# The tail of a six-layer windowed transformer: a new order of work on TensorE, ScalarE and VectorE

### What does this kernel compute?

```python
x = hidden_states                     # (8, 512, 128)
xn = layernorm(x)
s = chunked_attention(xn)             # 8 heads of 16, chunks of 12 tokens, soft cap, @ Wpost
y = xn
for i in range(6):                    # 16 heads of 64, windows of 32 tokens
    qkv = shift(y) @ Wqkv[i]          # shift: the upper 64 features come from the token before
    q, k = rotary(l2norm(q) * qs), rotary(l2norm(k) * ks)
    y = softmax(q @ k[own and last window] * 8 + mask) @ v @ Wo[i] + y
    h = layernorm(shift(y)) * g + b
    a, gate = split(h @ W1[i] + b1)
    y = (a * gelu(gate)) @ W2[i] + b2 + y
return x + s * silu(y)
```

### Which lines change?

The three lists of the tail are written in another order; no operation is added, removed or altered.

```diff
@@ tensor: (lag, step), called as step(NU + lag) @@
         for lag, step in ((0, variance), (0, score_masks), (0, window_scores), (0, turn_weights), (0, up_gates), (0, turn_queries),
-                          (0, up_values), (0, turn_keys), (0, window_values), (0, last_back), (1, score_masks), (1, window_scores),
-                          (1, down_projection), (1, out_projection), (1, turn_weights), (1, centre), (2, variance),
-                          (1, window_values), (2, turn_weights), (2, up_gates), (2, up_values), (2, window_values),
-                          (2, last_back), (3, out_projection), (3, down_projection), (3, centre), (4, variance),
+                          (0, up_values), (0, turn_keys), (0, window_values), (1, down_projection), (1, score_masks),
+                          (1, window_scores), (1, out_projection), (1, turn_weights), (1, centre),
+                          (1, window_values), (2, variance), (2, turn_weights), (2, up_gates), (2, window_values),
+                          (2, up_values), (0, last_back), (2, last_back), (3, out_projection), (3, down_projection), (3, centre), (4, variance),
                           (4, up_gates), (4, up_values), (5, down_projection), (4, last_back), (6, last_back)):
@@ scalar @@
         b = NT - 3
+        attention_out(act, NU)
         squared_features(act, b)
-        gate_exponential(act, b - 1)
         turned_keys(act, NU - 2)
         inverse_deviation(act, b)
-        attention_out(act, NU)
         inverse_norms(act, NU - 1)
         nc.scalar.preload_act_table_set(GELU)
         weights_copied(act, NU)
@@
         gates(act, b, NU)
         turned_keys(act, NU - 1)
         nc.scalar.preload_act_table_set(LN_EXP)
+        attention_out(act, NU + 1)
         exponentials_of(act, NU)
-        attention_out(act, NU + 1)
+        gate_exponential(act, b - 1)
         exponentials_of(act, NU + 1)
+        weights_copied(act, NU + 1)
         squared_features(act, b + 1)
-        weights_copied(act, NU + 1)
+        attention_out(act, NU + 2)
+        inverse_deviation(act, b + 1)
+        weights_copied(act, NU + 2)
         gate_exponential(act, b)
-        inverse_deviation(act, b + 1)
-        attention_out(act, NU + 2)
-        weights_copied(act, NU + 2)
         nc.scalar.preload_act_table_set(GELU)
         attention_out(act, NU + 3)
         gates(act, b + 1, NU + 2)
@@ vector @@
         b = NT - 3
         normalised(dve, b)
         maxima(dve, NU)
-        gated_output(dve, b - 1)
         differences(dve, NU)
         gated_up(dve, b)
-        maxima(dve, NU + 1)
+        fed_forward(dve, b)
         sums(dve, NU)
         inverse_sums(dve, NU)
+        maxima(dve, NU + 1)
         differences(dve, NU + 1)
-        fed_forward(dve, b)
         attended(dve, b + 1)
         sums(dve, NU + 1)
         inverse_sums(dve, NU + 1)
-        residual(dve, b - 1)
+        gated_output(dve, b - 1)
         normalised(dve, b + 1)
         gated_output(dve, b)
         gated_up(dve, b + 1)
+        residual(dve, b - 1)
         attended(dve, b + 2)
         residual(dve, b)
         fed_forward(dve, b + 1)
```

### Where does the old version spend its time?

One profiled execution on the slowest core, in us unless ns is written; L12 is line 12 of the kernel. 1 busy time (PEld: TensorE's weight loads), 2 busy tenths in 40 slices (PEclk: granted clock), 3 DMA queues, 4 the chain that ended last, 5 costly groups with the idle time before them and its releaser, 6 DMA issues.

```text
span 452.8 us, 21599 instructions; the slowest of 8 cores (446.0 to 452.8 us)
## 1 busy us (share of the span) xinstructions
PE 422.5 (93%) x8946; PEld 356.1 (79%) x8946; DVE 384.1 (85%) x696; ACT 364.3 (80%) x786; POOL 328.1 (72%) x312
## 2 busy tenths in 40 slices
PE   1897999999999999999999998999999999998884
PEld 1565788888888887888888887788887888887773
DVE  4858898988898988988988899988998998987553
ACT  3557798898988879988898997979989877987464
POOL 2857998858978957977968886967987965766100
PEclk9998999999999999999999999999999999999895
DMA  6855322343431344431344531254431132431000
GB/s 175 282 138 146 101 72 78 101 125 109 127 106 41 99 123 116 125 104 41 96 114 112 141 102 39 77 146 109 129 106 39 49 86 59 127 103 44 2 11 15
DMA packets 34472, 44.34 MB, mean 98 GB/s; under 512 B 6268, under 2 KB 22216, under 8 KB 34376
## 3 DMA queue, kind: packets, MB, share of 16 engines
q1 hardware_dynamic: 34376, 42.96, 34.0%
HBM read 18.39 MB, written 0.56 MB: 42 GB/s over the span
## 4 chain that ended last, share of the span: by engine, by line
PE 67%; ACT 17%; DVE 9%; issue 4%; DMA 1%; POOL 1%; SPq 0%; DVEq 0%; ACTq 0%; POOLq 0%
PE ps L320 11%; PE ps L614 9%; PE ps L355 9%; PE ps L308 6%; PE ps L334 5%; PE ps L310 5%; PE ps L309 5%; PE ps L364 5%; DVE rprod L1161 3%; PE ps L510 3%; ACT L894 3%; ACT L886 3%; ACT sq L853 2%; PE ps L639 2%; PE ps L533 2%
## 5 line engine op out<-in xcount | busy, mean ns | idle before, releaser
L1161 DVE TENSOR_TENSOR rprod<-ps,tab 128x1024 f32<-128x1024 f32 x96 | 117.0, 1219 | 11.8 <-PE ps L310 7.9
L1291 POOL TENSOR_TENSOR qs<-rprod 128x512 f32<-128x512 f32 x96 | 122.1, 1288 | 0.0
L1327 POOL TENSOR_TENSOR pr<-pr,rinv 128x512 f32<-128x512 f32 x48 | 50.1, 1044 | 89.4 <-DVE rinv L1099 89.4
L1307 POOL TENSOR_TENSOR qs<-qs,rr 128x512 f32<-128x512 f32 x96 | 98.2, 1044 | 6.1 <-ACT rr L774 5.9
L308 PE MATMUL ps<-wh,xl 128*128 128x512 f32 x144 | 66.8, 464 | 4.6 <-DVE xl L1148 2.4
L320 PE MATMUL ps<-con,qs 128*128 128x128 f32 x384 | 59.1, 278 | 0.3 <-POOL qs L1307 0.3
L1104 DVE TENSOR_REDUCE ssq<-sq 128x16 f32<-128x1024 f32 x48 | 58.2, 1213 | 0.7
L310 PE MATMUL ps<-wh,xh 128*128 128x512 f32 x144 | 58.2, 404 | 0.0
L309 PE MATMUL ps<-wl,xh 128*128 128x512 f32 x144 | 58.2, 404 | 0.0
L355 PE MATMUL ps<-pt,vsh 64*64 64x32 f32 x768 | 48.9, 222 | 1.1 <-DVE pr L1085 1.1
L614 PE MATMUL ps<-oT,wo 128*128 128x128 f32 x384 | 48.0, 279 | 0.4 <-ACT oT L708 0.4
(11 more groups left out here) (137 smaller groups left out, 1079.4 us busy)
## 6 DMA issues: line engine op xcount, KB each, us to landing
raw<-in_Wqkv SPq DMA_DIRECT2D x36, 256.0 KB, 3.1
vsh<-vnat SPq DMA_DIRECT2D x48, 192.0 KB
vnx<-vnat SPq DMA_DIRECT2D x96, 64.0 KB
wo<-in_Wo SPq DMA_DIRECT2D x6, 512.0 KB, 4.2
vsx<-vnat SPq DMA_DIRECT2D x48, 64.0 KB
vsx<-vnat SPq DMA_DIRECT2D x84, 32.0 KB
vsh<-vnat SPq DMA_DIRECT2D x36, 64.0 KB
w<-in_W SPq DMA_DIRECT2D x6, 341.0 KB, 3.2
```

The lines of the kernel that those rows point to most:

```text
L1161: return nc.vector.tensor_tensor(prod[:, :, j, :].rearrange("p c (h d) -> p c h d", d=DH), ps[:, bank, :].rearrange("p (h d) -> p h d", d= ...
L1291: nc.gpsimd.tensor_tensor(qs[:, u % 2, j].rearrange("p (h s d) -> p h s d", s=2, d=HALF), prod[:, 0, j].rearrange("p (h s d) -> p h s d", ...
L1307: nc.gpsimd.tensor_tensor(q3, q3, rr[:, 8 * j:8 * j + 8].unsqueeze(2).broadcast_to([P, 8, DH]), ALU.mult).then_inc(ts["normed"], 1)
```

### How fast was the old version?

| | |
|---|---|
| median of 3 runs | 452.84 us (450.53 to 455.97) |
| profiled execution | 454.58 us, its span 452.8 us (core 3, the slowest; the others 446.0 to 449.1) |
| TensorE busy | 422.5 us, 93% |
| VectorE, ScalarE, GpSimd busy | 85%, 80%, 72% |
| share of the chain that ended last | PE 67%, ACT 17%, DVE 9%, issue 4% |
| granted clock of TensorE, mean | 0.982 of full speed |

### What was expected?

The prediction took the kernel after the last projection as one dependent chain through TensorE, ScalarE and VectorE. From 452.84 us, 3.5 off and 2.5 on, net 1.0 gained, gave 451.8 us, range 449.2 to 454.8.

### Faster or slower?

Slower: a run takes 0.52% more time than it did.

| | before | after |
|---|---|---|
| median of 20 runs | 453.11 us (450.53 to 476.08) | 455.01 us (453.72 to 494.46) |
| ratio to before | 1 | 1.0052, 95% interval 1.003 to 1.0074 |
| profiled execution, its span | 454.58, 452.8 us | 454.49, 452.7 us |
| spans of the eight cores in it | 446.0 to 452.8 us | 448.9 to 452.7 us |
| mean core span over the runs | 448.5 us | 451.0 us |

The kernel became slower by half a per cent. Runs in which one die showed a lower granted clock than usual are left out of all ratios and mean core spans. The slowest core alone hides it in the two profiles (452.8 against 452.7 us), because what comes before the tail differs by several microseconds from core to core; the mean over the cores shows it, 2.5 us.

A forecast was written before the change was run, and what follows sets the result against it.

The forecast's parts named there:

- The down projection moves into the wait for the heads' copy: Before the last unit's masks: output projection 2.6 us sooner, 1.48 for the down projection, some 1.1 for the earlier copy.
- The clock stays up in the first stretch: At block 22's output projection: shorter idle may keep the clock up, 16 matmuls 2.05 instead of 3.07 us, another 1.0 us.
- The values of the last units gain about 3.5 us in all: At the last units' values, after block 22's output projection: about 3.5 us sooner, most of it then given back.
- the sum: Over the tail: 3.5 us off, 2.5 on, net 1.0 us gained of 452.84; all else stays.
- Block 21's transpose back now stands ahead of block 23's output projection: Block 23's output projection waits for gates, gx, block 20's residual and the transpose, some 2.5 us after the oT copy.
- The strongest way to the other side: New idle before block 23's output projection drops the clock, first stretch keeps its low clock: 454.4 us.

### Why was the prediction wrong?

The slowdown (ratio 1.0052, interval 1.003 to 1.0074; mean core span, that is the mean over the eight cores and the runs, 448.5 to 451.0 us) has two main causes, two waits that the new order puts on TensorE:

- *The hold.* VectorE's residual of block 20 moved behind block 22's gx; the transpose back of block 21 waits for that residual; block 23's output projection stands behind the transpose. In the new order, moving the transpose behind the output projection took the mean core span from 451.0 to 448.55 us. In the old order, moving that one residual, and nothing else, took it from 448.56 to 451.65 us and the ratio to 1.0068.
- *The late normalising.* VectorE now does block 20's output gating ahead of block 22's normalising, and block 22's up projection waits 1.72 us. In the new order, putting the gating behind the normalising left 0.93 us of that wait and took the mean core span from 451.0 to 448.7 us. It was not tried in the old order.

Either move alone brings the kernel level with the one before (ratios 0.9992, interval 0.996 to 1.0024, and 1.0014, 0.9981 to 1.0047), and both together bring it to 445.9 us and a ratio of 0.9927 (0.9902 to 0.9951). So each wait is as large as the whole loss, and what they hide is a gain of 2.6 us. Behind both waits TensorE's clock falls on some cores, which makes each dearer.

Point by point, with times into the tail counted on each core from VectorE's add of block 21:

- *The down projection moves into the wait for the heads' copy, and block 22's output projection comes 2.6 us sooner.* Right in kind. It starts 10.8 to 10.9 us into the tail instead of 13.7 where the clock had fallen, 2.9 us sooner; on the cores at full clock it was 12.9, and there the gain is 2.05 us.
- *The clock stays up in the first stretch, another 1.0 us.* It did, on every core, but before the change it had fallen there on three of eight only. The granted clock of 0.65 was read on one core, the slowest, and taken for all. Against that core the two gains together did reach the forecast at block 22's add (after 12.9 us, as on every core of the new order, instead of 16.8).
- *The values of the last units gain about 3.5 us in all.* This is the step that failed. At the full clock unit 46's heads are copied 3.0 us sooner (15.2 instead of 18.15 us into the tail), but the copy of unit 47's heads, from which the rest was counted, starts 20.1 us into the tail (core 0 after) instead of 21.3 (core 1 before), 1.2 us sooner. What was lost lies in block 22's feed-forward, which the sum left out as unchanged and whose first up projection stands ahead of unit 47's values: the 2.05 us at block 22's add shrink to 0.5 at its normalising. The variance now stands behind unit 46's values, the deviation behind the heads' copy, and block 20's gating ahead of the normalising on VectorE. The gating, for which the sum had no term, costs 0.83 us there (the inverse deviation is ready at 428.26, the normalising, L1041, begins at 429.09). Putting it behind the normalising brought 0.8 us directly and 2.4 us in the mean core span.
- *Block 21's transpose back now stands ahead of block 23's output projection and holds it for 2.5 us behind the copy.* It stood there before, too; new is that the residual it waits for comes late on VectorE. The wait was right and its size nearly: at the full clock the output projection started 2.8 us behind the copy's start in the new order and 0.6 in the old, 2.2 us. With the gain at 1.2 instead of 3.5, the sum is not 1.0 us gained but about 1 us lost, which is what the one core after that kept its clock shows: block 23's add after 24.9 us, against 24.0 before. The heads' copy and the output projection, core 0 after (its tail begins at 412.45), then core 1 before (at 411.58):

```profile
432.52 0.58 ACT L708 COPY oT<-ps 128x512 f32<-128x512 f32 x1 [1.65 <-PE ps L355]
435.32 2.01 PE L614 MATMUL ps<-oT,wo 128*128 128x128 f32 x16
```

```profile
432.85 0.59 ACT L708 COPY oT<-ps 128x512 f32<-128x512 f32 x1 [0.67 <-PE ps L355]
433.49 2.05 PE L614 MATMUL ps<-oT,wo 128*128 128x128 f32 x16 [0.45 <-ACT oT L708]
```

- *The strongest way to the other side: the idle ahead of block 23's output projection drops the clock, while the first stretch keeps its low clock, 454.4 us.* A fall of the clock came about, but not where it was put, and the first stretch kept the full clock. The clock fell first at another idle, 1.72 us ahead of block 22's up projection, for which the prediction had no term. Seven of eight cores ran the second part of that projection at half rate, 1.65 instead of 0.93 us, and block 23's output projection after it in 3.3 to 3.6 instead of 2.0. With ten matmuls whose result nobody reads put into the gap all eight kept 0.93, but four then lost the clock in the hold, and the kernel gained only 0.65 us of mean core span.
- *451.8 us.* The measured median was 455.01, outside 449.2 to 454.8. Block 23's add on the cores whose clock fell comes 26.8 to 28.2 us into the tail, up to 3.2 us behind the 24.9 of the core that kept it. On the mean of the eight cores it comes after 27.2 us instead of 24.7; of these 2.5 us about 0.9 is the order, as read at the full clock, and by estimate the other 1.5 the clock, which the sum had as a gain of 1.0.

What the variance behind unit 46's values costs by itself was not tried, nor was the new order of ScalarE's list.

The clock's behaviour has a rule in the Trainium skill, "TensorE: Matmul & The Clock Gate", Part 1: a monitor gates the clock to 1.2 or 2.4 GHz by how busy TensorE has been lately. The stretches here agree: 0.50 behind the idle, 1.00 where matmuls filled it.

### What carries over to other kernels?

When a list is reordered, follow each moved operation to the one that waits for it on another engine, and then to what stands behind that one in its own list: here a residual of 0.29 us held sixteen matmuls for 2.2 us. Add up the chain from the new lists engine by engine up to the next shared point, and don't carry a gain at one point on to the end; a gain of 2.05 us at block 22's add was 0.5 at its normalising. For a time set by the slowest of eight cores, read the clock and the stage's length on all eight before pricing a clock effect from one.

### What did the runs show of the hardware?

- The granted clock fell behind idles as short as 0.93 us, and not on all cores under the same list: behind the same idle of 1.72 us three cores ran the next six matmuls in 1.65 us and five in 0.93. In the two kernels with the idle of 0.93 us it fell there on one core of eight in one and on none in the other. How much the work before such an idle counts was not tried. So the same tail took 34.4 us on one core and 38.8 on another.
- On the seven cores of the changed kernel whose clock had fallen to 1.2 GHz, block 23's sixteen matmuls took 3.3 to 3.6 us; at 2.4 GHz they took 1.95 to 2.05.
- The first gating product (L1019) took 1.02 us while GpSimd multiplied the weights, and the same operation 0.28 us three microseconds later with GpSimd idle, on each of the eight cores; with the gating moved behind the normalising, clear of GpSimd's product, both took 0.28 us:

```profile
426.42 1.04 POOL L1327 TENSOR_TENSOR pr<-pr,rinv 128x512 f32<-128x512 f32 x1 [2.35 <-DVE rinv L1099]
```

```profile
429.75 0.28 DVE L1019 TENSOR_TENSOR gated<-sT,X 128x128 f32<-128x128 f32 x1
```

  The Trainium skill, "GPSIMD Engine Reference", section Specifications, says that GpSimd shares its SBUF interfaces with VectorE and contends with instructions there that have two SBUF inputs. This product has two, and the trace agrees, with 1.02 against 0.28 us; and the difference of 0.74 is, by estimate, most of the 0.83 us by which the normalising came late.
